# Four-layer graph network: the last layer's quad loads split between SyncE's queue and GpSimd's software queue

**Trace summary.** One profiled execution on the slowest core, in us unless ns is written; L12 is line 12 of the kernel. 1 busy time (PEld: TensorE's weight loads), 2 busy tenths in 40 slices (PEclk: granted clock), 3 DMA queues, 4 the chain that ended last, 5 costly groups with the idle time before them and its releaser, 6 DMA issues.

```text
span 2083.2 us, 29645 instructions
## 1 busy us (share of the span) xinstructions
PE 1305.2 (63%) x8438; PEld 1087.9 (52%) x8439; DVE 929.0 (45%) x2842; ACT 240.7 (12%) x468; POOL 1249.9 (60%) x1278
## 2 busy tenths in 40 slices
PE   4554555455554477676766658999081148986678
PEld 2454555455553466676666648999030014445455
DVE  7666565657556244444444447775300001035232
ACT  3000000000001011112121111111000000012222
POOL 0777777777777777777777777777767740000000
PEclk9687777787785555555555558998596579997788
DMA  5655454555510333323322210000091257998995
GB/s 179 201 155 169 142 183 136 165 151 154 171 42 1 75 79 77 80 78 78 76 78 80 74 45 1 0 0 1 22 419 64 90 195 291 399 321 209 270 261 144
DMA packets 159887, 278.75 MB, mean 134 GB/s; under 512 B 44527, under 2 KB 94763, under 8 KB 153451
## 3 DMA queue, kind: packets, MB, share of 16 engines
q1 hardware_dynamic: 116554, 236.12, 34.8%
q0 software_dynamic: 40064, 41.32, 9.1%
q10 hardware_dynamic: 3232, 0.82, 0.2%
HBM read 221.87 MB, written 56.29 MB: 134 GB/s over the span
## 4 chain that ended last, share of the span: by engine, by line
POOL 40%; PE 21%; issue 18%; DMA 15%; DVE 2%; ACT 2%; POOLq 0%; DVEq 0%; ACTq 0%; SPq 0%
POOL rings L677 20%; POOL pairs_by_src L688 20%; PE acc L910 9%; PE acc L959 7%; DMA rings<-relation_rows,idx_ring 6%; DMA big<-pairs_by_src 5%; DMA rings<-attention_rows,idx_ring 3%; PE acc L1226 2%; ACT big L813 1%; DMA relation_rows<-big 1%; ACT big L794 1%; PE acc L916 1%; DMA pairs_by_src<-dup_val,idx_by_src 0%; PE acc L1206 0%; PE acc L1168 0%
## 5 line engine op out<-in xcount | busy, mean ns | idle before, releaser
L910 PE MATMUL acc<-rings 128*65 128x128 f32 x3328 | 475.4, 307 | 271.9 <-DMA rings<-relation_rows,idx_ring 255.7
L910 PEld LDWEIGHTS acc<-rings 128*65 128x65 f32 x3328 | 415.2, 158 | 290.8 <-issue 278.1
L677 POOL DMA_INDIRECT rings<-relation_rows,idx_ring x416 | 428.4, 1030 | 183.5 <-issue 171.9
L688 POOL DMA_INDIRECT pairs_by_src<-dup_val,idx_by_src x416 | 417.1, 1003 | 137.9 <-issue 137.9
L952 PE MATMUL acc<-attend_mem,rings 128*128 x1664 | 368.1, 422 | 176.2 <-DVE rings L1320 176.0
L677 POOL DMA_INDIRECT rings<-attention_rows,idx_ring x416 | 393.7, 946 | 132.1 <-issue 118.7
L952 PEld LDWEIGHTS acc<-attend_mem,rings 128*128 128x128 f32 x1664 | 358.8, 332 | 186.2 <-issue 186.2
L959 PE MATMUL acc<-big,attend_mem 128*64 128x512 f32 (+1 forms) x800 | 173.1, 571 | 161.4 <-DMA big<-pairs_by_src 161.4
L959 PEld LDWEIGHTS acc<-big,attend_mem 128*64 128x64 f32 x800 | 67.6, 144 | 256.0 <-DMA big<-pairs_by_src 175.0
L1377 DVE TENSOR_SCALAR rings<-iota_bf,col_local,score 128x256 f32<-128x256 bf16 x416 | 141.8, 411 | 42.0 <-PE acc L910 40.5
L1351 DVE TENSOR_SCALAR rings<-iota_bf,col_local 128x256 f32<-128x256 bf16 x416 | 150.1, 361 | 0.0
(11 more groups left out here) (256 smaller groups left out, 1076.0 us busy)
## 6 DMA issues: line engine op xcount, KB each, us to landing
big<-pairs_by_src SPq DMA_DIRECT2D x24, 2048.0 KB, 14.7
pairs_by_src<-zeros SPq DMA_DIRECT2D x25, 1792.0 KB
big<-pairs_by_src SPq DMA_DIRECT2D x20, 1920.0 KB, 13.9
big<-key_rows SPq DMA_DIRECT2D x52, 512.0 KB, 4.3
big<-pairs_by_src SPq DMA_DIRECT2D x48, 512.0 KB, 16.6
big<-pairs_by_src SPq DMA_DIRECT2D x12, 1536.0 KB, 10.9
rings<-local_rows SPq DMA_DIRECT2D x52, 256.0 KB, 3.4
rings<-relation_rows,idx_ring POOLq DMA_INDIRECT x416
```

Source lines behind the costliest of these rows:

```text
L677: pool.indirect_dma_start(ring[h][:, u, 0:width], None, table, bass.IndirectOffsetOnAxis(ap=idx_ring[h][:, u:u + 1], axis=0),).then_inc(ga ...
L688: pool.indirect_dma_start(pairs_by_src, bass.IndirectOffsetOnAxis(ap=idx_by_src[:, t:t + 1], axis=0), pair_val[:, t:t + 1], None).then_inc ...
L910: m = pe.matmul(node_sums[:, bass.ds(at[u] * P + w * P, P)], rows[h][:, u, :], onehot[h][:, u, w * P:(w + 1) * P], start=False, stop=False ...
```

**Old kernel.**

| | before |
|---|---|
| time, median of 3 runs | 2091.44 us (2084.14 to 2091.56) |
| profiled execution, its time / span | 2085.17 us / 2083.2 us |
| TensorE matmul busy | 1305.2 us (63%) |
| VectorE busy | 929.0 us (45%) |
| GpSimd busy | 1249.9 us (60%) |
| SyncE's queue (hardware): packets, MB, share of 16 DMA engines | 116554, 236.12, 34.8% |
| GpSimd's queue (software): packets, MB, share | 40064, 41.32, 9.1% |
| last layer | about 1857 us (first load) to the end; TensorE from 1900 us |

**Reference program.**

```python
def _L3_gnn_ref(x, edge_row, edge_col, edge_val, weight, bias):
    support = x @ weight
    msgs = edge_val[:, None] * support[edge_col]
    out = jax.ops.segment_sum(msgs, edge_row, num_segments=x.shape[0])
    return out + bias

edge_index = jnp.stack([src, dst])
h = jnp.maximum(_layernorm(x, axis=-1), 0.0)
x = x + _L0_gnn_ref(h, L0_gnn_weight_r, src, dst, edge_type_8)
h = jnp.maximum(_layernorm(x, axis=-1), 0.0)
x = x + _L1_gnn_ref(h, L1_gnn_W_attn, L1_gnn_b_attn, L1_gnn_w_out, src, dst)
h = jnp.maximum(_layernorm(x, axis=-1), 0.0)
x = x + _L2_gnn_ref(h, edge_index, edge_weight, ...)
h = jnp.maximum(_layernorm(x, axis=-1), 0.0)
x = x + _L3_gnn_ref(h, src, dst, edge_weight, L3_gnn_weight, L3_gnn_bias)
```

**Modification.** Of the four loads of a quad slot SyncE now issues the two for partitions 0 to 63, and GpSimd the two for partitions 64 to 127, each with a semaphore of its own that VectorE waits for. GpSimd issues the first two slots before it gathers the last rows of `support`, all others behind that gather, each as soon as the quad that held the slot has been transposed. Number, size and target of the loads stay as they were.

```diff
--- before.py
+++ after.py
@@ -371,6 +371,7 @@
         node_at_ready = sem("node_at_ready")
         carried_ready = sem("carried_ready")
         slot_here = [sem(f"slot_here{i}") for i in range(SLOTS)]
+        upper_here = [sem(f"upper_here{i}") for i in range(SLOTS)]
         slot_done = sem("slot_done")
         rows_scaled = sem("rows_scaled")
         ext_t_ready = sem("ext_t_ready")
@@ -462,7 +463,19 @@
 
         def here_count(n):
 
-            return sum(16 * QUADS if m in QUAD_SLOTS else 16 for m in range(n % SLOTS, n + 1, SLOTS))
+            return sum(16 * QUADS // 2 if m in QUAD_SLOTS else 16 for m in range(n % SLOTS, n + 1, SLOTS))
+
+        def slot_free_for(engine, n):
+
+            m = n - SLOTS
+            if m >= 2 * PASS_SLOTS:
+                g, kind, j = LAST_SLOTS[m - 2 * PASS_SLOTS]
+                if kind == "quad":
+                    engine.wait_ge(cells_turned, QUAD_SLOTS.index(m) + 1)
+                else:
+                    engine.wait_ge(plain_turned, (g + 1) * PLAIN)
+            elif m >= 0:
+                engine.wait_ge(slot_done, m + 1)
 
         def blocks_of(table):
             return table.rearrange("(b p) c -> p b c", p=P)
@@ -492,18 +505,6 @@
                 nothing = zeros[:, :].bitcast(F32).unsqueeze(1).to_broadcast([P, EXT * NB // NB // (BANK // 2), BANK // 2])
                 sp.dma_start(pairs_by_src[bass.ds(it * (P * EXT), P * EXT), :]
                              .rearrange("(p k c) x -> p k (c x)", p=P, c=BANK // 2), nothing).then_inc(zeroed, 16)
-
-            def slot_free_for(n):
-
-                m = n - SLOTS
-                if m >= 2 * PASS_SLOTS:
-                    g, kind, j = LAST_SLOTS[m - 2 * PASS_SLOTS]
-                    if kind == "quad":
-                        sp.wait_ge(cells_turned, QUAD_SLOTS.index(m) + 1)
-                    else:
-                        sp.wait_ge(plain_turned, (g + 1) * PLAIN)
-                elif m >= 0:
-                    sp.wait_ge(slot_done, m + 1)
 
             def load_pass(k, reached):
 
@@ -516,7 +517,7 @@
                     first, width, count = SPANS[part]
                     for b0 in range(0, NB, count):
                         b1 = min(b0 + count, NB)
-                        slot_free_for(n)
+                        slot_free_for(sp, n)
                         sp.dma_start(slot_mem[:, n % SLOTS, 0:(b1 - b0) * width].rearrange("p (b c) -> p b c", b=b1 - b0),
                                      cells[:, b0:b1, first:first + width]).then_inc(slot_here[n % SLOTS], 16)
                         n += 1
@@ -527,10 +528,10 @@
                 plain = pairs_by_src[0:CELLS, :].rearrange("(b p c) x -> p b (c x)", p=P, c=EXT)
                 for g, kind, j in LAST_SLOTS:
                     n = last_slot(g, kind, j)
-                    slot_free_for(n)
+                    slot_free_for(sp, n)
                     if kind == "quad":
                         s0, count = (g * GT * P + j * HALF_ROWS) // 32, quad_rows(g, j)
-                        for q in range(QUADS):
+                        for q in range(QUADS // 2):
                             sp.dma_start(slot_mem[q * 32:(q + 1) * 32, n % SLOTS, 0:count * BANK].rearrange("p (s c) -> p s c", s=count),
                                          quads[:, s0:s0 + count, q * BANK:(q + 1) * BANK]).then_inc(slot_here[n % SLOTS], 16)
                     else:
@@ -702,11 +703,24 @@
                       ).then_inc(node_at_ready, 1)
             pool.iota(node_at[:, LEFT:NODES], [[1, NODES - LEFT]], base=LEFT, channel_multiplier=0
                       ).then_inc(node_at_ready, 1)
+            def load_upper_quads(at):
+
+                quads = pairs_by_src[0:CELLS, :].rearrange("(s p c) x -> p s (c x)", p=32, c=EXT)
+                for n in at:
+                    g, _, j = LAST_SLOTS[n - 2 * PASS_SLOTS]
+                    slot_free_for(pool, n)
+                    s0, count = (g * GT * P + j * HALF_ROWS) // 32, quad_rows(g, j)
+                    for q in range(QUADS // 2, QUADS):
+                        pool.dma_start(slot_mem[q * 32:(q + 1) * 32, n % SLOTS, 0:count * BANK].rearrange("p (s c) -> p s c", s=count),
+                                       quads[:, s0:s0 + count, q * BANK:(q + 1) * BANK]).then_inc(upper_here[n % SLOTS], 16)
+
+            load_upper_quads(QUAD_SLOTS[:2])
             pool.wait_ge(table_stored["gcn"], 16 * 2)
             for j in range(EB - VB):
                 pool.indirect_dma_start(support[:, VB + j, :], None, support_rows,
                                         bass.IndirectOffsetOnAxis(ap=ext_node[:, j:j + 1], axis=0)
                                         ).then_inc(support_here, 16)
+            load_upper_quads(QUAD_SLOTS[2:])
 
 
         @block.scalar
@@ -1731,6 +1745,7 @@
                 g, _, j = LAST_SLOTS[QUAD_SLOTS[n] - 2 * PASS_SLOTS]
                 rows_, slot = quad_rows(g, j), QUAD_SLOTS[n]
                 dve.wait_ge(slot_here[slot % SLOTS], here_count(slot))
+                dve.wait_ge(upper_here[slot % SLOTS], sum(16 * QUADS // 2 for m in QUAD_SLOTS if m <= slot and (slot - m) % SLOTS == 0))
                 if n >= TURNS:
                     dve.wait_ge(cells_used, n - TURNS + 1)
                 dve.transpose(turned_cells[:, n % TURNS, 0:rows_ * BANK].rearrange("p (b s c) -> p s b c", b=TALL, c=32),
```

**Outcome.**

| | before | after |
|---|---|---|
| time, median of 8 runs each | 2091.13 us (2084.14 to 2091.85) | 2119.78 us (2114.85 to 2124.26) |
| profiled execution, its time / span | 2085.17 / 2083.2 us | 2120.35 / 2118.4 us |

A forecast was written before the change was run, and what follows sets the result against it. It took TensorE's waits for plain loads in the last layer as the bound: +9 us in three late groups, -5 and -1 us in the first two, sum +3 us, giving 2094 us, range 2082 to 2107.

The forecast's parts named there:

- Where the limit lies: Last layer: TensorE waits for the plain loads, 19.25, 12.98, 10.40, 10.77 and 11.12 us; no quad load on the chain.
- The kind of harm: Last layer: GpSimd issues 1 MB of quads once a transpose frees the slot, beside the plain loads TensorE waits for.
- Its size: Late groups: 2.5 us by bytes at 420 GB/s, 4.8 us at the quads' rate; 3 us taken each, +9 us.
- the collision: Last layer: 1 MB of quads, not needed for almost a whole group, runs beside the awaited plain loads.
- The gain at the first two groups: Waits before the last layer's first two plain loads: smaller backlog wins 8.5 and 2 us, collision leaves 5 and 1.
- backlog: Quads queued ahead of the last layer's first two plain loads, making those waits 8.5 and 2 us above later ones.
- The strongest way to the other side: Last layer: queues share engines, plain loads hardly delayed, the whole backlog goes, -8.5 - 2 us, to 2080 us.
- the doubled rate: Quad loads: filling two quarters of the partitions at once might double their rate of about 218 GB/s.

**Why the forecast of no clear change was wrong.**

The forecast was 2094 us (2082 to 2107), 3 us above before. The kernel became 1.44% slower (2091.1 to 2119.8 us) because the loads that were moved to a second queue, half of the "quads" (loads of 512 KB into 32 partitions each, in rows of 2 KB), now run beside the "plain" loads (128 partitions, rows of 6 KB) that TensorE waits for. With the same loads on the same software queue, but issued only after the plain loads had landed, it took 2084.7 us, a ratio of 0.9989 (0.9971 to 1.0006). Only the moment of issue differs between the two kernels, and the whole loss is gone.

**Where the limit lies: right.** The prediction named the plain loads (3.1 MB over 128 partitions, once for each group of 512 nodes) as what TensorE waits for in the last layer. They stayed so: the five waits for them grew from 64.5 to 87.4 us in the profiled executions.

**The kind of harm: right.** It said that GpSimd, free of SyncE's order, would issue quads as soon as a transpose on VectorE frees their slot (one of four buffers), at the moment of the plain loads' issue. A transpose ends 0.5 us after that issue in the trace after, and GpSimd's loads start 0.8 us after it.

**Its size, 3 us for each of the three late groups and 4.5 us in the first two together: wrong, and the largest part of the error.** The late waits grew by 6.8, 6.1 and 2.7 us. Over all five waits the collision cost 27.0 us (87.4 us for the 60.4 with the quads held back), where the prediction had 13.5. Two things were missed. First, the price per byte. The prediction took a value between 2.5 us (bytes at the full 420 GB/s) and 4.8 us (bytes at the quads' own 218 GB/s) and leaned to the low end. The wait before the third group grew by 6.8 us with 1.43 MB of quads ahead of the last plain byte: 4.7 us per MB, where 218 GB/s make 4.6. With the quads on ScalarE's hardware queue it grew by 3.5 us with 0.85 MB, 4.2 us per MB, and with rows of 4 KB there by 6.8 us with 1.41 MB, 4.8 us per MB. Over the last three waits of these three kernels it was 4.1 to 5.3 us per MB with packets of about 4 KB and 3.2 to 4.2 with packets of 2 KB. So a slow kind of load cost its neighbour about what its bytes take at their own 218 GB/s, somewhat less in small packets, and not what they take at the full rate. Second, the amount. The prediction counted one slot, 1 MB; the plain loads were held up so long that the second slot, which came free 8.5 us later, joined in. The last of the five grew by only 2.7 us as only 0.52 MB of quads moved in it; the last group is a small one.

**What decides the amount: not foreseen.** While two queues have work they move equally many packets (80 against 78 in 3 us), so a queue's share follows the size of its packets. The plain loads have packets of 6.1 KB, the quads on a hardware queue 2.0 KB, one row each, and on GpSimd's software queue 3.8 KB on average. At 2 KB the added waits are about half as long, and the time is 0.49% above that of before; with 4 KB rows on the same hardware queue it is 1.38% above. With rows of 1 KB on the software queue the data packets kept their size and the waits before the last three of these groups changed by under 0.2 us. The Trainium skill, page "DMA: Bandwidth & Descriptors", section "Queues, rings and completion order", says that each DMA engine goes round the queues that have work and finishes a whole packet of one before it switches; the packet counts here agree with it. The same page, section "SWDGE vs HWDGE vs iDMA", has packets of up to 4096 bytes by preference as the unit of that switching; the software queue's 0.32 MB in 78 packets (4.1 KB) agree, while the plain loads' packets on SyncE's hardware queue, 6.1 KB, are larger.

**The end of the third layer: a term that the prediction did not have.** It counted nothing for the first group's quads. But their slots come free while the third layer's last load is still under way, and that load was then waited for by TensorE for 11.8 us in place of 1.7, and the last layer began 9.2 us later than before, 8 us of it from this wait (1.2 us had come in earlier). With only these quads held back the kernel took 2110.8 us, a ratio of 1.0098 for 1.0144: about 9.6 us, a third of the loss and the second largest part of the error.

**The gain at the first two groups, 8.5 + 2 us of backlog, of which 5 + 1 us would be left after the collision: wrong.** These two waits went from 19.25 and 12.98 us to 19.77 and 19.73, 7.3 us more where 6 us less was forecast. Even with no collision they only fell to 17.48 and 11.90 us, 2.9 us for the hoped 10.5 (4.1 us over all five waits). The backlog would have gone if two quarters at once had doubled the quads' rate, and in the run without a collision the two queues together moved 2.31 MB of quads in 10 us, 231 GB/s, where one queue moves about 218.

**The strongest way to the other side, 2080 us: did not come,** since it needed both the doubled rate and plain loads that are hardly delayed. The run without a collision shows what was left of it, a time that can't be told from that of before.

**The sum.** In the two profiled executions 35.2 us came in: 22.9 us in the five waits and about 8 us at the third layer's end. Of the rest 1.2 us stood there before any of the moved loads was issued, and some 3 us lie in the last layer outside the waits: from its first transpose to the end, without the five waits, it takes 120.4 us for 117.3. There the granted clock between the waits reads 0.84 and 0.87 for 0.88 and 0.90 (TensorE works at full clock, 2.4 GHz, a smaller part of the time). The longer waits don't explain it: with waits as long (88.4 us), but the loads into 64 partitions at once, the same stretches took 117.5 us, and with the quads held back and short waits (60.4 us) they took 118.3 us at clocks of 0.85 and 0.86. So most of these 3 us vary from run to run; what moves them stays open.

**To carry to other kernels.**

An in-order queue is also a priority: the load that was issued first goes first. Before a load that is not urgent is given a queue of its own, look at what will be in flight when its wait is released, and hold it behind the urgent loads; here that one wait made the difference between +1.44% and no change. If two queues must overlap, count what gets in by packets: the non-urgent queue should have the small ones, and here what it moved cost the urgent load 3.2 to 5.3 us per MB.

**What the runs showed of the hardware.**

- A queue's packet need not be one row of the load. Hardware queues: 2.0 KB for rows of 2 KB, 6.1 KB for rows of 6 KB. GpSimd's software queue: 4.1 KB for rows of 2 KB and of 1 KB alike (3616 and 4032 packets for 13.1 MB; less 16 small ones for each of 26 and 52 loads, 3200 in both).
- What two queues of quads reach together depends on more than their number, and the cause stays open. Both quarters of the same rows, from SyncE and GpSimd with no plain loads between, came to 231 GB/s (2026 to 2036 in the run without a collision). From SyncE and ScalarE, with different rows in flight, it was mostly 320 to 390 GB/s until the load issued by ScalarE ended, in these slices of 0.25 us of 2008 to 2018:

```profile
GB/s 303 385 336 360 369 377 320 369 328 336 360 385 393 377 377 369 393 344 361 320 344 352 369 369 393 385 385 377 385 262 205 221 229 188 221 213 197 172 57 41
```

So two hardware queues come to 1.5 to 1.8 times the 218 GB/s of one, near the doubling that the prediction hoped for, but only once the plain loads are through; the kernel was still 0.49% slower than before.
